# A graph network on one core: tables ordered by partition, eight-tile stores, index columns for 14 blocks, one-hot rows compared in pairs

### What does this kernel compute?

```python
h = relu(layernorm(x))
for W_self, W_neigh, b, act in three_layers:        # SAGE
    agg  = segment_sum(h[src], dst)
    h    = act(h @ W_self + (agg / max(deg, 1)) @ W_neigh + b)
x = x + h
h = relu(layernorm(x))                              # attention over the same edges
s = sum_c(Q * K) / sqrt(32)                         # 8 heads; a number per node and head
e = exp(leaky_relu(s[src] + s[dst]) - segment_max)  # with a loop on each node
attn = segment_sum(e * V[src]) / segment_sum(e)
h = batch_norm(h + attn @ Wo + bo)
x = x + batch_norm(h + relu(h @ W1 + b1) @ W2 + b2)
```

### What does the change do?

The tables of h, of values, of x1 and of the attention's output are laid out with the partition outermost, so that a partition's rows of consecutive tiles are neighbours in DRAM; the source index of an edge is recomputed to match, by three more VectorE instructions at the start. In the first two layers h is stored eight tiles at a time (and the last tile alone). The index columns come for 14 blocks at once. The one-hots are compared two groups at a time, by a tensor-by-tensor instruction with both operands broadcast, instead of singly by a tensor-by-scalar one; TensorE waits for a pair.

```diff
-    x1_dram = dram("x1_dram", (NT, P, D))
+    x1_dram = dram("x1_dram", (P, NT, D))
-    hc_dram = dram("hc_dram", (NT, P, KD * P))
+    hc_dram = dram("hc_dram", (P, NT, KD * P))
...
+        def by_partition(table):
+
+            return table.rearrange("(p t) d -> p t d", t=NT)
...
             link(dve.tensor_copy(raw_f, raw_i))
+            link(dve.tensor_scalar(node_tile, raw_i[:, 1], 7, None, ALU.logical_shift_right))
+            link(dve.tensor_scalar(raw_f[:, 1], raw_f[:, 1], float(NT), None, ALU.mult))
+            link(dve.scalar_tensor_tensor(raw_f[:, 1], node_tile, float(1 - P * NT), raw_f[:, 1], ALU.mult, ALU.add))
...
-        IR = SLOTS * BJ
-        HALF = ROUNDS // 2
+        IR = BB * BJ
+        HALF = KS // 2
+        PER = BB // SLOTS
...
-            eng.dma_start(idx[:, half, :], src_e[:, bass.ds(i * IR, IR)]).then_inc(idx_in[half], 16)
+            eng.dma_start(idx_v[:, half, :], src_e[:, bass.ds(i * IR, IR)]).then_inc(idx_in[half], 16)
...
-                    for s in range(SLOTS):
+                    for n in range(BB):
+                        i, s = (i2 * 2 + half) * PER + n // SLOTS, n % SLOTS
...
+        nodes_twice = iota_t[:].rearrange("p (o n) -> p o n", o=1).broadcast_to([P, 2, P])
+
+        def ends_of(at):
+
+            return dst_e[:, bass.ds(at, 2)].rearrange("p (j o) -> p j o", o=1).broadcast_to([P, 2, P])
...
-                for j in range(BJ):
-
-                    dve.wait_ge(W["onehot_used"], since("onehot_used", w, (b + t) * BJ + j + 1))
-                    dve.tensor_scalar(onehot[:, j, :], iota_t[:], dst_e[:, bass.ds(b * BJ + j, 1)], None,
-                                      ALU.is_equal).then_inc(W["onehot_made"], 1)
+                for j in range(0, BJ, 2):
+
+                    dve.wait_ge(W["onehot_used"], since("onehot_used", w, (b + t) * BJ + j + 2))
+                    dve.tensor_tensor(onehot[:, j:j + 2, :], nodes_twice, ends_of(b * BJ + j), ALU.is_equal).then_inc(W["onehot_made"], 2)
...
-                        pe.wait_ge(W["onehot_made"], since("onehot_made", l, (b + t) * BJ + j + 1))
+                        if j % 2 == 0:
+                            pe.wait_ge(W["onehot_made"], since("onehot_made", l, (b + t) * BJ + j + 2))
...
-            def store(t):
-                act.wait_ge(W["h_made"], since("h_made", l, t + 1))
-                act.dma_start(to[t], h_nodes[:, t, :]).then_inc(W["stored"], 16)
+            def store(t, n=1):
+                act.wait_ge(W["h_made"], since("h_made", l, t + n))
+                act.dma_start(to[:, bass.ds(t, n), :], h_nodes[:, bass.ds(t, n), :]).then_inc(W["stored"], 16)
...
-                    for j in range(BJ):
-                        dve.wait_ge(G["a_used"], (b + t) * BJ + (j + 1))
-                        dve.tensor_scalar(onehot_v[:, j, :], iota_t[:], dst_e[:, bass.ds(b * BJ + j, 1)], None,
-                                          ALU.is_equal).then_inc(G["a_made"], 1)
+                    for j in range(0, BJ, 2):
+                        dve.wait_ge(G["a_used"], (b + t) * BJ + (j + 2))
+                        dve.tensor_tensor(onehot_v[:, j:j + 2, :], nodes_twice, ends_of(b * BJ + j), ALU.is_equal).then_inc(G["a_made"], 2)
```

More of the change, by code:

```diff
@@ L62, in gnn_kernel @@
     GO = 7
+    GS = 8
     ROUNDS = NB // SLOTS
     assert NB % SLOTS == 0 and NB % (2 * BB) == 0 and KD == 2 and R <= P and BB == 2 * SLOTS
-    assert NT % GO == 0 and BATCHES % 2 == 0 and NT - BATCHES * BT == 1
+    assert NT % GS == 1 and NT % GO == 0 and BATCHES % 2 == 0 and NT - BATCHES * BT == 1
     def dram(name, shape, dt=F32):
@@ L171, in gnn_kernel @@
         idx_v = sb("idx_v", [P, 2, BB * BJ], I32)
-        idx = idx_v[:, :, 0:SLOTS * BJ]
         s_node = sb("s_node", [P, NT, HEADS])
@@ L196, in gnn_kernel @@
         raw_16 = arena[0:HB, o_keep + 10 + BE:o_keep + 10 + 2 * BE].bitcast(I16).rearrange("p (h e) -> p h e", h=2)
+        node_tile = arena[0:HB, o_keep + 8:o_keep + 8 + 2 * BE].bitcast(I32).rearrange("p (h e) -> p h e", h=2)
         o_unit = o_keep + 10 + 2 * BE
@@ L369, in walk_tables_vector @@
             dve.tensor_scalar(need[:], need_f, float(BJ), None, ALU.max).then_inc(walk_made, 1)
-        EDGES_TURNED = 5
+        EDGES_TURNED = 8
         WALKED = EDGES_TURNED + 9
@@ L444, in walk_tables_tensor @@
             pe.wait_ge(ident_made, 1)
-            pe.wait_ge(walk_made, 1)
             for k in range(2):
+                pe.wait_ge(walk_made, (1, 4)[k])
                 for h in range(2):
@@ L505, in norm_x_scalar @@
         def norm_x_scalar(act):
-            rows = tables[0].rearrange("(t p) d -> p t d", p=P)
+            rows = by_partition(tables[0])
             for g in range(len(ln_groups) + 1):
@@ L526, in gnn_kernel @@
                      onehot_made=BJ * PAIRS, base_moved=NT, agg_done=NT, deg=2 * NT, mean_made=NT, self_made=NT,
-                     turned=NT, lhs_made=NT, out_done=NT, h_made=NT, stored=16 * NT, landed=16 * BJ * ROUNDS)
+                     turned=NT, lhs_made=NT, out_done=NT, h_made=NT, stored=16 * (NT // GS + 1), landed=16 * BJ * ROUNDS)
         W = {n: sem(n) for n in TOTAL if n != "landed"}
@@ L547, in rounds @@
                 for half in range(2):
-                    i = i2 * 2 + half
                     pool.wait_ge(idx_in[half], i2 * 16 + (w * HALF + 1) * 16)
-                    for s in range(SLOTS):
+                    for n in range(BB):
+                        i, s = (i2 * 2 + half) * PER + n // SLOTS, n % SLOTS
                         may_fill(i, s)
@@ L553, in rounds @@
                         for j in range(BJ):
-                            k = s * BJ + j
-                            pool.indirect_dma_start(ring[:, k, 0:width], None, table,
-                                                    bass.IndirectOffsetOnAxis(idx[:, half, k:k + 1], 0)).then_inc(landed[s], 16)
+                            pool.indirect_dma_start(ring[:, s * BJ + j, 0:width], None, table,
+                                                    bass.IndirectOffsetOnAxis(idx_v[:, half, n * BJ + j:n * BJ + j + 1], 0)
+                                                    ).then_inc(landed[s], 16)
             first_and_rest(pool, HALF, rounds)
@@ L577, in rounds @@
                     if more:
-                        load_indices(sp, i + 2, half)
+                        load_indices(sp, i2 * 2 + half + 2, half)
             with sp.Fori(0, HALF - 1) as i2:
@@ L749, in sage_scalar @@
         def sage_scalar(act, l):
-            to = (tables[l + 1].rearrange("(t p) d -> t p d", p=P) if l < 2 else x1_dram)
+            to = by_partition(tables[l + 1]) if l < 2 else x1_dram
             def own_rows(t):
@@ L770, in step @@
                 act.activation(h_nodes[:, t, :], dense[:, 0:D], ACT.Relu).then_inc(W["h_made"], 1)
-                store(t)
             def x_load(t):
@@ L801, in sage_scalar @@
             if l < 2:
-                first_and_rest(act, NT, step)
+                first_and_rest(act, GS, step)
+                store(0, GS)
+                with act.Fori(1, NT // GS) as g:
+                    with act.Fori(g * GS, g * GS + GS) as t:
+                        step(t)
+                    store(g * GS, GS)
+                step(NT - 1)
+                store(NT - 1)
             else:
@@ L860, in values_out_scalar @@
             act.wait_ge(Q["s_made"], t + 1)
-            act.dma_start(vs_table.rearrange("(t p) d -> t p d", p=P)[t], vs_tile).then_inc(Q["vs_out"], 16)
+            act.dma_start(by_partition(vs_table)[:, bass.ds(t, 1), :], vs_tile.rearrange("p (o d) -> p o d", o=1)).then_inc(Q["vs_out"], 16)
         def project_vector(dve, t):
@@ L1078, in weigh @@
                         for j in range(BJ):
-                            pe.wait_ge(G["a_made"], (b + t) * BJ + (j + 2))
+                            if j % 2 == 0:
+                                pe.wait_ge(G["a_made"], (b + t) * BJ + (j + 3))
                             pe.matmul(agg[:, 0:RW], onehot_v[:, j, :], v_ring[:, (b - (k - k % 2) * BB) * BJ + j, :],
@@ L1100, in attend_scalar @@
             act.dma_start(w_o, Wo.rearrange("(k p) n -> p k n", p=P)).then_inc(late_in, 16)
-            v_rows = vs_table.rearrange("(t p) d -> t p d", p=P)
-            act.dma_start(x_tile[:], v_rows[0, :, 0:D]).then_inc(G["v_in"], 16)
+            v_rows = by_partition(vs_table)
+            act.dma_start(x_tile[:], v_rows[:, 0, 0:D]).then_inc(G["v_in"], 16)
             for n, count in (("agg_taken", 1), ("carry_zero", 1), ("lhs_made", 1), ("h_made", KD), ("stored", 16)):
@@ L1159, in take_out @@
                 act.wait_ge(G["h_made"], (u + 2) * KD)
-                act.dma_start(hc_dram[t], h_flat).then_inc(G["stored"], 16)
+                act.dma_start(hc_dram[:, bass.ds(t, 1), :], h_flat.rearrange("p (o d) -> p o d", o=1)).then_inc(G["stored"], 16)
             def weigh(k):
@@ L1169, in weigh @@
                     act.wait_ge(G["attn_made"], u + 1)
```

(6 more changed lines are left out.)

### Where does the old version spend its time?

How to read it: one execution, slowest core, us unless ns; L and a number is a source line. 1 busy time by engine, 2 the same in 40 slices (tenths; PEclk the granted TensorE clock), 3 DMA queues, 4 the chain that set the end, 5 groups by cost and what they waited for, 6 DMA issues and landing times. The chain is left out here.

```text
span 6875.1 us, 87233 instructions
## 1 busy us (share of the span) xinstructions
PE 4446.7 (65%) x15890; PEld 2818.6 (41%) x15891; DVE 2201.7 (32%) x6854; ACT 495.1 (7%) x1196; POOL 3029.1 (44%) x3154
## 2 busy tenths in 40 slices
PE   4777777767777776767676666715555555555668
PEld 2444444434444444434444444403333333333434
DVE  2222222222222222223333333404444433444453
ACT  1000000000000000000000000000000000000112
POOL 4555555555555555454444444363344433334200
PEclk8777888877887877878777887857777777677779
DMA  5222222232222222222222222232222222222121
GB/s 158 77 77 77 80 79 80 79 84 77 78 76 77 79 76 77 73 83 82 84 82 84 85 83 84 84 99 67 78 78 76 80 71 67 76 72 80 56 94 37
DMA packets 279146, 547.32 MB, mean 80 GB/s; under 512 B 76094, under 2 KB 176262, under 8 KB 277262
## 3 DMA queue, kind: packets, MB, share of 16 engines
q0 software_dynamic: 150528, 414.45, 21.3%
q10 hardware_dynamic: 83422, 75.04, 3.4%
q1 hardware_dynamic: 45136, 57.22, 2.5%
HBM read 489.53 MB, written 56.14 MB: 79 GB/s over the span
## 5 line engine op out<-in xcount | busy, mean ns | idle before, releaser
L555 POOL DMA_INDIRECT arena<-h_table,idx_v x2352 | 2229.7, 948 | 2171.3 <-SPq L574 1407.4
L655 PE MATMUL banks<-arena 128*128 x5856 | 1766.4, 441 | 1065.4 <-issue 642.0
L655 PEld LDWEIGHTS banks<-arena 128*128 128x128 f32 x5856 | 1186.3, 215 | 1566.9 <-issue 1375.6
L607 DVE TENSOR_SCALAR arena<-iota_t,dst_e 128x128 f32<-128x128 f32 x2928 | 836.8, 301 | 2368.3 <-PE banks L655 1104.6
L950 POOL DMA_INDIRECT arena<-vs_table,idx_v x784 | 795.9, 1015 | 1209.3 <-SPq L984 926.2
L1080 PE MATMUL banks<-arena 128*128 x1952 | 614.8, 470 | 254.7 <-DVE arena L1352 212.4
L658 PE MATMUL banks<-zeros 128*128 128x512 bf16 x2440 | 734.9, 420 | 0.0
L1080 PEld LDWEIGHTS banks<-arena 128*128 128x128 f32 x1952 | 425.0, 227 | 442.7 <-issue 350.6
L1006 PE MATMUL banks<-arena 128*112 x732 | 320.4, 560 | 367.3 <-issue 230.2
L658 PEld LDWEIGHTS banks<-zeros 128*128 128x128 bf16 x2440 | 262.2, 107 | 280.0 <-issue 86.2
L678 PE MATMUL banks<-arena,lhs 128*128 128x256 f32 x1176 | 351.6, 451 | 6.2 <-ACT lhs L759 1.4
(11 more groups left out here) (225 smaller groups left out, 2602.2 us busy)
## 6 DMA issues: line engine op xcount, KB each, us to landing
arena<-h_table,idx_v POOLq DMA_INDIRECT x2352
arena<-dst_dram SPq DMA_DIRECT2D x14, 1792.0 KB, 6.6
h_table<-arena ACTq DMA_DIRECT2D x98, 128.0 KB
arena<-vs_table,idx_v POOLq DMA_INDIRECT x784
tiles<-hln_dram ACTq DMA_DIRECT2D x64, 128.0 KB
hc_dram<-lhs ACTq DMA_DIRECT2D x64, 128.0 KB
tiles<-vs_table ACTq DMA_DIRECT2D x63, 128.0 KB
vs_table<-arena ACTq DMA_DIRECT2D x49, 132.0 KB, 1.8
```

Of the source, the lines that this page charges most:

```text
L555: pool.indirect_dma_start(ring[:, k, 0:width], None, table, bass.IndirectOffsetOnAxis(idx[:, half, k:k + 1], 0)).then_inc(landed[s], 16)
L607: dve.tensor_scalar(onehot[:, j, :], iota_t[:], dst_e[:, bass.ds(b * BJ + j, 1)], None, ALU.is_equal).then_inc(W["onehot_made"], 1)
L655: pe.matmul(agg[:, 0:D + 1], onehot[:, j, :], ring[:, (b % SLOTS) * BJ + j, 0:D + 1], start=False, stop=False).then_inc(W["onehot_used"], 1)
```

### How long did it take before?

| what | before |
|---|---|
| median of 3 runs | 6888.25 us (6885.51 to 6905.37) |
| profiled execution | 6877.09 us, span 6875.1 us |
| TensorE busy | 4446.7 us (65%) |
| VectorE busy | 2201.7 us (32%) |
| ScalarE busy | 495.1 us (7%) |
| GpSimd busy | 3029.1 us (44%) |
| granted TensorE clock, mean | 0.778 |
| gathers of the three layers (line 555) | 56.9 to 4404.1 us |
| stores of h to a table (line 763) | 98, 128 KB each |
| one-hot compares of the attention stage (line 1352) | 976, 248.0 us busy, 273.5 us idle before them |

### Faster or slower?

Change in run time: +5.5%.

The changed kernel takes 7285.39 us, the median of 10 runs (7257.56 to 7295.33); the kernel before, in the same sessions, 6897.09 us (10 runs). The ratio is 1.0551, 95% interval 1.0524 to 1.0578: 5.5% slower, where 16% faster was forecast. The profiled execution of the changed kernel spans 7272.3 us.

A forecast was written before the change was run, and what follows sets the result against it. The prediction took the aggregation layers to be bound by a compare stall beside gather issue, holding TensorE, then the slots, then the gathers. 6888 - 950 (layers) - 120 (attention) - 20 (stores, loads) gave about 5800 us, range 5450 to 6250.

The forecast's parts named there:

- Where the stall sits: In the aggregation layers, one-hot compares idled 2368 us beside gather issue; the stall was taken to belong to the tensor-by-scalar form.
- The sum: In the aggregation layers, a tile falls from 27.5 to 20 us at best, 1100 us over 147 tiles; 950 counted.
- The pair's price: In the one-hot compares, a pair costs some 0.35 us against twice 0.29, at the product's 1.2 ns an element.
- The attention stage: The attention stage's compares give perhaps 120 us.
- Layout, stores, index loads: Wider stores, half as many index loads and three more compares at the start are worth 20 us either way.
- The other side: Paired compare blocks longer against gather issue, gathers drawn out: 1 us more per tile, about 7050 us; slower 0.03.

### Why was the prediction wrong?

The main cause: a tile's end (dividing its sums by the degrees, turning them, multiplying with the weights) waits for a signal from TensorE, and that signal comes late while GpSimd issues gathers without a break. The paired compare lets the fourth ring slot of a tile come free before the tile's end, so its four gathers follow the other twelve without a break, and the tile's end waits behind sixteen gathers instead of running beside the last four. With the paired compare as the only change the kernel took 7292.4 us, with everything but the pair 6903.4 us (before: 6897.1, after: 7285.4). With the pair kept and the fourth slot held until the tile's sums are divided it took 6774.8 us, and the idle time before the division, 615 us before the change and 1534 after, fell to 772.

- **Where the stall sits (wrong).** The prediction read 2368 us of idle time before the single compares as a conflict of the tensor-by-scalar form with gather issue, since a tensor-by-tensor product in the attention stage showed only 78 us. Except for the first of each of 14 batches, that product comes without a wait for another engine's count in front of it; this is the difference that was overlooked. The paired tensor-by-tensor compare has 2086 us of idle time before it in turn, and the stall moved to an instruction that nobody had touched: the first step of the division, one element per partition read from PSUM, has 1534 us of idle time before it instead of 615. What stalls beside a long run of gathers is the wait for a signal from TensorE: compare and division both wait for one. ScalarE does too: with slots freed one block later its copy behind TensorE's transposes began at 2216.73, 2.6 us after the last gather had been issued (2213.19 + 0.95).
- **The shared port (small).** With the paired compare a gather takes 962 ns instead of 948, 14 ns x 2352 = 33 us, and the paired compares keep to 415 to 502 ns. "SBUF — State Buffer" of the Trainium skill, section "Who interferes with whom", states that VectorE's tensor-by-scalar form can, in its two-port modes, lock GpSimd out of a shared port, and that a tensor-by-tensor with two SBUF inputs contends with GpSimd instructions that read SBUF. The trace shows little of either in size; the stall is elsewhere.
- **The sum (wrong in its shape).** Two steps failed here: the stall that the sum took out did not go, and the overlap that it counted on does not take place. A tile was to fall from 27.5 us to 20, the larger of GpSimd's 16 gathers (20 us) and TensorE's blocks and tile end (19.5 us), run beside each other. They do not run beside each other: in one tile of the changed kernel's timeline, 2217.01 to 2236.84 are gathers, the division starts at 2239.74, the next tile's first matmuls at 2246.32, the next gather at 2249.97. The stages add up, to 33 us from gather to gather. Before, four gathers of 1.25 us stood beside the tile's end, and putting them ahead of it costs up to 5 us; the median time from one tile's division to the next's, in the first two layers, went from 28.3 to 32.1 us. Over the three layers the last gather starts 411.8 us later (4404.1 to 4815.9), 2.8 us for each of 147 tiles.
- **A smaller term.** TensorE idles ahead of the tile's end and then runs it at a lower clock. In one tile's end, from 2239 to 2245 us of the changed kernel, the granted clock was 0.50, that is 1.2 GHz, after 9.4 us without a matmul; in a tile's end of the kernel before (2241 to 2247) it was 0.80, a mean of the two levels. The window of the changed kernel, that of the one before, and the matmuls with the weights before and after:

```profile
2239.00:2245.00 6.00, 4.24 (x10) 2.81 (x11) 1.85 (x6) 0.60 (x1) 0.00 (x0) 0.50 0.00 0
```

```profile
2241.00:2247.00 6.00, 5.09 (x19) 2.76 (x18) 1.91 (x8) 0.60 (x1) 3.48 (x4) 0.80 0.31 87
```

```profile
L678 PE MATMUL banks<-arena,lhs 128*128 128x256 f32 x1176 | 351.6, 451 | 6.2 <-ACT lhs L759 1.4
...
L693 PE MATMUL banks<-arena,lhs 128*128 128x256 f32 x1176 | 461.2, 561 | 10.8 <-issue 5.5
```

  (Columns of the windows: window, its length, busy time of TensorE, its weight loads, VectorE, ScalarE and GpSimd, granted clock, DMA share, GB/s.) The matmuls with the weights at a tile's end went from 451 to 561 ns each, and their busy time from 351.6 to 461.2 us: 110 us, at most 0.75 us of a tile's 2.8.
- **The pair's price (mis-sized).** It was put at 0.35 us, where the 1.2 ns an element that it was taken from give 0.31, and measured 0.425. "VectorE: DVE Perf Modes" of the Trainium skill, section "The TRN2 errata — SBUF-src ops pay a fixed extra latency per instruction", gives (N+151)/0.96 ns for an fp32 tensor-by-tensor add, found exact at N of 512 and 2048; for 256 elements an estimate by it is 424 ns, and the trace agrees. The price was not on the path: VectorE's busy time fell, and the kernel became slower.
- **The attention stage (wrong, small).** 120 us were expected from its compares. They did get cheaper (248.0 to 197.2 us busy), but the idle time before them went from 273.5 to 349.0 us, and everything behind the layers became 14.6 us shorter (2471.0 to 2456.4).
- **Layout, stores, index loads (right).** "20 us either way" holds as far as it can be measured: with only these the ratio to before is 1.0017 (0.9984 to 1.0051). The sum counted the 20 us as a gain all the same.
- **The other side.** The forecast named a slower outcome of about 7050 us, by a paired compare blocked against gather issue and gathers drawn out. That slower side came true for another cause: the compare keeps to its 425 ns, the gathers lose 33 us in all, and the loss comes from the tile's end behind sixteen gathers.

Two things stay open. What delays TensorE's signals: counting half as often (7282.6 us) and moving half the bytes (7282.6 us) both left it as it was, so it is neither the number of those counts nor the gathers' bytes; the number of rows and the gather issue itself were not varied. TensorE's ends in the trace are modelled, so a late count and a late end can't be told apart there. Signals from VectorE to TensorE came at once in the same stretches. And why the pair lets the fourth block's counts through earlier (the slot was freed 11.4 us after the tile's first gather in the tile shown, 17.0 before) was not isolated.

### What carries over to other kernels?

Before speeding up a consumer, ask what it will release and what that will run into: here faster compares freed a slot sooner, and the gathers it set off delayed the work that everything waited for. When one group's idle time has no named partner and ends as another engine's burst ends, look whether it is the instruction or the wait that stalls, by comparing with instructions that wait for nothing. Here sixteen indirect gathers in one run cost more than the same gathers in shorter runs, because the work beside them needed answers from TensorE; one wait that held four of them back was worth some 7% against the changed kernel and 1.6% (1.0 to 2.2) against the kernel before.

### What was unexpected of the hardware?

- Beside gathers issued without a break (one each 1.25 us), counts from TensorE reached VectorE late: the one that closes a tile's sums came at 2239.72, with its matmul recorded as over at 2231.18, and in the kernel before four counts of one block, recorded as done by 2229.8, came at 2232.81, 2234.92, 2237.73 and 2239.84. A few gathers do not do it: with one each 1.24 to 1.35 us from 2217.01 on, counts came in time until 2222.67. Over the trace, the closing count came more than 1 us late in 136 of the 145 recorded tiles of the changed kernel and in 18 of 139 of the kernel before.
- SyncE's own instructions (waits, counts, register work) last longer in that state too. Between the first and the last gather of the changed kernel's three layers, 386 of the 1691 records of SyncE with four or more gathers started in the 5 us before lasted 0.69 us or more; with two or fewer it was 12 of 1847.
- Halving the bytes of 2352 gathers (547 to 393 MB in the whole program) moved neither their time on GpSimd (962 to 960 ns) nor the kernel's.
